# A vision-transformer tower with attention and a routed feed-forward layer, rebuilt around dense fp32 scores, a bias tile written by GpSimd and a ring of banks

## The edit

- The scores are plain fp32 products, one per half of the rows and head, with 32 rows of contraction that hold two neighbouring heads; the queries of even heads have zeros at odd heads and the other way round. The two heads of a unit lie in different row groups of the array. A pair needs 5 query and key chunks instead of 6, with no split.
- GpSimd writes, per unit, a tile with the bias of buckets 0 and 1 (eight multiplications and one addition). VectorE adds bucket 2 in the bank with two masked instructions per head, then two `tensor_tensor_reduce` add the tile, scale by -1/4, write the probabilities' buffer and take the minimum. ScalarE no longer copies the scores.
- The transposed probabilities are not split; the value products are fp32 with 32 output rows, and the two heads of a unit write different column groups of the array into one bank.
- The inverse sums are broadcast and transposed instead of being spread by a product; the projection has 2 chunks of contraction instead of 3.
- The gates are transposed, copied out and then broadcast to 128 partitions by 16 DMAs per pair; gate products and selectors are gone. VectorE does relu and gate of all twelve tiles, ScalarE the square.
- Fixed banks for each kind of work become: three for scores, one for values, one for the second product, and three in a ring that all other products take in a fixed order. The schedule is given in half steps (one head each).

```diff
-                for half in range(2):
-                    nc.tensor.matmul(at, queries[both, g, rows], k[both, 0, g, keys], start=True, stop=False)
-                    last = nc.tensor.matmul(at, queries[high_rows, g, rows], k[high_rows, 1, g, keys], start=False, stop=True)
+                for half in range(2):
+                    for e in range(2):
+                        n = head_of(U, e)
+                        chunk, key_chunk = (n % 2, 0) if n < 8 else (2, 1)
+                        first = n // 2 * SLOT if n < 8 else n % 2 * 64 + (n - 8) // 2 * SLOT
+                        slot = slice(first, first + SLOT)
+                        last = nc.tensor.matmul(SCORE[(2 * U + e) % SCORE_BANKS][0:HALF, half * TOKENS:(half + 1) * TOKENS],
+                                                queries[slot, buf, chunk, rows], k[slot, buf, key_chunk, keys],
+                                                start=True, stop=True)
...
-            def bias(U, e):
-                for i, m in enumerate((2, 1, 0)):
-                    for half in range(2):
-                        nc.vector.scalar_tensor_tensor(out=sc[:, half, lo:hi], in0=masks[:, half, m, lo:hi],
-                            scalar=diff[:, 2 * img + half, at:at + 1], in1=sc[:, half, lo:hi], op0=ALU.mult, op1=ALU.add)
-            def row_max(U, e):
-                nc.vector.tensor_reduce(neg_max[:, U % PROB_BUFS, e, :], probs[:, U % PROB_BUFS, e], AX.X, ALU.max, negate=True)
+            def bias_and_max(N):
+                sc = SCORE[N % SCORE_BANKS]
+                for half in range(2):
+                    lo, hi = window(half, 2)
+                    cols = sc[0:HALF, half * TOKENS + lo:half * TOKENS + hi]
+                    nc.vector.scalar_tensor_tensor(out=cols, in0=wide_masks[:, half, lo:hi],
+                        scalar=diff[:, pair % 2, 2 * img + half, at:at + 1], in1=cols, op0=ALU.mult, op1=ALU.add).then_inc(biased, 1)
+                if e == 0:
+                    dve.wait_ge(bias_ready, U + 1)
+                for half in range(2):
+                    dve.wait_ge(biased, 2 * N + half + 1)
+                    nc.vector.tensor_tensor_reduce(out=probs[:, N % PROB_BUFS, half, :], in0=cols,
+                        in1=bias_tile[:, U % TILE_BUFS, e, half, :], scale=-(HD ** -0.5), scalar=3.0e38,
+                        op0=ALU.add, op1=ALU.min, accum_out=low[:, N % PROB_BUFS, half:half + 1]).then_inc(max_ready, 1)
...
-            def low_probs(U, jt):
...
+            def bias_of(U):
+                for e in range(2):
+                    for half in range(2):
+                        pool.tensor_scalar(own_tile[:, buf, e, half, :], ident[0:HALF, 0:HALF], diff[...], None, ALU.mult)
+                for e in range(2):
+                    for half in range(2):
+                        lo, hi = window(half, 1)
+                        last = pool.tensor_scalar(bias_tile[:, buf, e, half, lo:hi], near_masks[:, half, lo:hi],
+                                                  diff[...], None, ALU.mult)
+                pool.tensor_tensor(own_cols, own_cols, own_tile[:, buf], ALU.add).then_inc(bias_ready, 1)
...
-                terms = [(e, jt, part) for e in range(2) for jt in range(2) for part in (probs_th, probs_tl)]
-                for i, (e, jt, part) in enumerate(terms):
-                    last = nc.tensor.matmul(bank[OUT][:, 0:TOKENS], v[:, 2 * img + jt, 2 * hp + e, :],
-                                            part[:, U % 2, jt, e * TOKENS:(e + 1) * TOKENS], ...)
+                for jt in range(2):
+                    for e in range(2):
+                        n, at = head_of(U, e), SLOT * out_tile(U, e)
+                        last = nc.tensor.matmul(OUT[at:at + SLOT, 0:TOKENS], v[:, 2 * img + jt, n * SLOT:(n + 1) * SLOT],
+                                                probs_t[:, (2 * U + e) % PROBT_BUFS, jt, :], ...)
...
-                nc.tensor.matmul(bank[gate_bank(f, i)][:, 0:PT], expert_sel[:, i, :], comb_t, start=True,
-                                 stop=True).then_inc(gate_ready, 1)
+            def gates(f):
+                for e in range(EXPERTS):
+                    sp.dma_start(gate[:, whole, :], source.unsqueeze(1).to_broadcast([1, 128, PT])).then_inc(gate_in[whole], 16)
+                    sp.dma_start(gate[rows, part, :], source.unsqueeze(1).to_broadcast([1, 64, PT])).then_inc(gate_in[part], 16)
...
+        def ring(*key):
+            return RING[RING_NO[key] % RING_BANKS]
+        def bank_free(engine, *key):
+            n = RING_NO[key]
+            if n >= RING_BANKS:
+                engine.wait_ge(ring_free[n % RING_BANKS], n // RING_BANKS)
...
+            for at in range(FIRST, LAST):
+                S, odd = divmod(at, 2)
+                if not odd and 0 <= S + 1 < ALL_UNITS:
+                    scores(S + 1)
+                if not odd and 0 <= S - 1 < ALL_UNITS:
+                    values(S - 1)
+                if 0 <= S < ALL_UNITS:
+                    probs_transposed(2 * S + odd)
+                for task in planned(at):
...
```

More of the change, by code:

```diff
@@ L63 @@
[L63 to L83, removed]
+Q_CHUNKS, K_CHUNKS = 3, 2
+QK_COLS = 128 * (Q_CHUNKS + K_CHUNKS)
+QK_ORDER = (0, 3, 1, 2, 4)
+QK_PRODUCTS = len(QK_ORDER)
+HEADS_OF = ({0: ((0, 2), (1, 3), (4, 6), (5, 7), (8, 10), (9, 11)),
+             1: ((4, 6), (5, 7), (0, 2), (1, 3), (8, 10), (9, 11))})
@@ L86, in buckets @@
+SHARED_AT, LOGT_AT, ROUTE_AT, KEEP_AT, GT_AT = (8, 9), 9, 10, 12, 13
+FC_AT = tuple(15 + i for i in range(RT))
+Y0_AT = (15, 15) + tuple(17 + i for i in range(RT))
+Y1_AT = (29, 29, 30, 31, 31, 32, 33, 33, 34, 35, 35, 36, 37, 37)
+Y1_LAST = Y0_AT
+FC_LOW_AT = tuple(1 + i for i in range(7))
+LAST = LATER * (PAIRS + 1) + 8
 def buckets():
@@ L103, in unit @@
 def unit(U):
[L105 to L126, removed]
@@ L129, in spread_out, with head_of @@
[L129 to L148, removed]
+    return U // UNITS, U % UNITS // (UNITS // 2), U % (UNITS // 2)
+def head_of(U, e):
+    return HEADS_OF[unit(U)[1]][unit(U)[2]][e]
@@ new lines, in out_tile, with y_order, planned @@
+def out_tile(U, e):
+    n, img = head_of(U, e), unit(U)[1]
+    return n // 2 if n < 8 else (n - 8) // 2 + 2 * img
+def y_order(f, b):
+    return (*SHARED_TILES, *range(RT))
+def planned(h):
+    tasks = []
+    for q in range(PAIRS):
+        f, base, next_base = q, LATER * (q + 1), LATER * (q - 1)
+        y1 = Y1_LAST if f == PAIRS - 1 else Y1_AT
+        for n, j in enumerate(y_order(f, 0)):
+            if base + Y0_AT[n] == h:
+                tasks.append(("y", f, 0, n))
+        for n, j in enumerate(y_order(f, 1)):
+            if base + y1[n] == h:
+                tasks.append(("y", f, 1, n))
+        if base + INV_AT == h:
+            tasks.append(("inv", f))
+        if base + INV_T_AT == h:
+            tasks.append(("inv_t", f))
+        for b in range(2):
+            if base + PROJ_AT[b] == h:
+                tasks.append(("proj", f, b))
+        if base + LN2_AT == h:
+            tasks.append(("ln2", f))
+        if base + XN2_AT == h:
+            tasks.append(("xn2", f))
+        if base + X2T_AT == h:
+            tasks.append(("x2t", f))
+        for n in range(2):
+            if base + SHARED_AT[n] == h:
+                tasks.append(("fc", f, SHARED_TILES[n]))
+        if base + LOGT_AT == h:
+            tasks.append(("logt", f))
+        if base + ROUTE_AT == h:
+            tasks.append(("route", f))
+        if base + KEEP_AT == h:
+            tasks.append(("keep", f))
+        if base + GT_AT == h:
+            tasks.append(("gt", f))
+        for i in range(RT):
+            if base + FC_AT[i] == h:
+                tasks.append(("fc", f, i))
+        if LN1_AT.get(q, next_base + LN1_LATER) == h:
+            tasks.append(("ln1", q))
+        if XN1_AT.get(q, next_base + XN1_LATER) == h:
+            tasks.append(("xn1", q))
+        if XT_AT.get(q, next_base + XT_LATER) == h:
+            tasks.append(("xt", q))
+        if max(next_base + PB_LATER, 10) == h:
+            tasks.append(("pb", q))
+        qk, v = QK_AT.get(q, tuple(next_base + at for at in QK_LATER)), V_AT.get(q, tuple(next_base + at for at in V_LATER))
+        for g in range(QK_PRODUCTS):
+            if qk[g] == h:
+                tasks.append(("qk", q, g))
+        for b in range(2):
+            if v[b] == h:
+                tasks.append(("v", q, b))
+        for t in range(TILES):
+            if TOK_AT[q][t] == h:
+                tasks.append(("tok", q, t))
+    for n, at in enumerate(FC_LOW_AT):
+        if at == h:
+            tasks.append(("fc_w", n))
+    if h == FIRST + 3:
+        tasks.append(("bias_w",))
+    return tasks
@@ L151, in vit_kernel, with ring_order @@
+def ring_order():
+    uses = []
+    for h in range(FIRST, LAST):
+        U, odd = h // 2, h % 2
+        if 0 <= U < ALL_UNITS:
+            uses.append(("pt", 2 * U + odd))
+        for task in planned(h):
+            if task[0] in ("tok", "qk", "v", "proj", "fc", "logt", "gt"):
```

(135 more changed lines are left out.)

1270 lines of the change are left out of this document (461 added, 809 removed).

## The program it belongs to

```python
h = patches(x) @ W.T + b                                   # 64 images, 196 tokens of 192 channels
q, k, v = split(layernorm(h) @ qkv_w.T); q *= hd ** -0.5   # 12 heads of 16
bias = take_along_axis(q @ rpe_w, bucket)                  # bucket of a token pair: 0..3, by distance
h = h + softmax(q @ k.T + bias) @ v @ proj_w.T + proj_b
n = layernorm(h)
scores = sigmoid(n @ router_w.T)
idx = top_k(scores + balance_bias, 2)                      # of 8 experts
tw = scores[idx] / (sum(scores[idx]) + 1e-20)
routed = sum over experts of combine * (relu(n @ w1[e]) ** 2 @ w2[e])
out = h + relu(n @ w_fc_sh) ** 2 @ w_proj_sh + routed
```

## Baseline

| | before |
|---|---|
| median of 3 runs | 550.99 us |
| the profiled execution: time of its slowest core | 548.2 us |
| its span in the profile | 548.2 us |
| busy: TensorE, VectorE, ScalarE, GpSimd | 474.7, 408.3, 270.6, 266.6 us |
| the chain that ended last, by engine | VectorE 46%, TensorE 45% |
| its largest lines | VectorE L808 30%, TensorE L1035 15%, TensorE L1257 12% |
| GpSimd TENSOR_TENSOR 98x392, mean (L490) | 1,056 ns |
| GpSimd TENSOR_TENSOR 98x96, mean (L441) | 408 ns |
| cores | 526.6 to 548.2 us, mean granted clock 0.793 to 0.822 |

### One profiled run, no edit

The page is one execution under the profiler, slowest core; times in us unless marked ns, Lnnn a source line. Parts: engine busy times, 40 slices in busy tenths (PEclk is TensorE's granted clock), DMA queues, the critical chain, the costliest instruction groups (busy, mean ns, idle before and its releaser), DMA issues.

```text
span 548.2 us, 7981 instructions; the slowest of 8 cores (526.6 to 548.2 us)
## 1 busy us (share of the span) xinstructions
PE 474.7 (87%) x2578; PEld 381.7 (70%) x2578; DVE 408.3 (74%) x1028; ACT 270.6 (49%) x853; POOL 266.6 (49%) x291
## 2 busy tenths in 40 slices
PE   8794967977875999997989989979968799998997
PEld 6663856855764777785968767858857578775776
DVE  1549999999999997849599998494899981533122
ACT  0146655776573664464466765454646554121111
POOL 4223866565463453364483655363756267331121
PEclk9895978985585655596988995877979599986799
DMA  7950100000000000000000000000000000000000
GB/s 227 306 204 1 45 23 23 2 1 0 1 2 0 1 1 1 0 1 1 2 1 0 2 2 22 1 1 2 0 1 1 2 22 1 1 0 23 0 1 23
DMA packets 6638, 13.00 MB, mean 24 GB/s; under 512 B 1324, under 2 KB 3472, under 8 KB 6340
## 3 DMA queue, kind: packets, MB, share of 16 engines
q1 hardware_dynamic: 6596, 12.49, 7.5%
HBM read 11.28 MB, written 1.20 MB: 23 GB/s over the span
## 4 chain that ended last, share of the span: by engine, by line
DVE 46%; PE 45%; ACT 2%; issue 2%; SPq 2%; DMA 2%; POOL 1%; DVEq 0%; ACTq 0%
DVE probs L808 30%; PE bank L1035 15%; PE bank L1257 12%; DVE neg_max L816 4%; PE bank L1139 3%; PE bank L1121 3%; DVE xn L751 3%; PE bank L1234 3%; PE bank L1171 2%; DMA x<-in_x 2%; PE bank L1104 2%; PE bank L1049 1%; SPq L377 1%; DVE stats L727 1%; PE bank L1105 1%
## 5 line engine op out<-in xcount | busy, mean ns | idle before, releaser
L808 DVE SCALAR_TENSOR_TENSOR probs<-masks,v_raw,probs 98x140 f32<-98x140 uint8 (+2 forms) x576 | 247.0, 500 | 4.5 <-ACT probs L580 4.4
L490 POOL TENSOR_TENSOR probs_tl<-probs_t,probs_th 98x392 fp32r<-98x392 f32 x96 | 101.2, 1056 | 27.8 <-ACT probs_t L605 23.9
L486 POOL TENSOR_TENSOR probs_th<-probs_t,one 98x392 fp32r<-98x392 f32 x48 | 45.9, 957 | 138.1 <-ACT probs_t L605 138.1
L1257 PE MATMUL bank<-w_out,hid 128*98 128x192 f32 (+1 forms) x448 | 103.5, 388 | 0.0
L588 ACT ACTIVATE probs<-probs,neg_max 98x196 f32<-98x196 f32 x192 | 87.6, 470 | 22.9 <-DVE neg_max L816 22.9
L1257 PEld LDWEIGHTS bank<-w_out,hid 128*98 128x98 f32 (+1 forms) x448 | 83.8, 198 | 12.7 <-issue 9.5
L1035 PE MATMUL bank<-x2t,w_fc 128*128 128x392 f32 (+1 forms) x280 | 86.8, 428 | 0.0
L1121 PE MATMUL bank<-ident,probs 98*98 98x98 f32 x384 | 61.3, 292 | 10.3 <-ACT probs_t L605 7.5
L1139 PE MATMUL bank<-probs_th,v 98*128 98x196 f32 x192 | 58.7, 333 | 13.0 <-ACT o L613 13.0
L1035 PEld LDWEIGHTS bank<-x2t,w_fc 128*128 128x128 f32 (+1 forms) x280 | 55.0, 214 | 19.6 <-issue 19.1
L605 ACT COPY probs_t<-bank 98x392 f32<-98x392 f32 x96 | 47.6, 496 | 39.7 <-PE bank L1121 39.6
(11 more groups left out here) (109 smaller groups left out, 660.7 us busy)
## 6 DMA issues: line engine op xcount, KB each, us to landing
x<-in_x SPq DMA_DIRECT2D x16, 294.0 KB, 7.4
hid<-in_w_fc SPq DMA_DIRECT2D x1, 1792.0 KB, 13.6
w_out<-in_w_out SPq DMA_DIRECT2D x1, 1344.0 KB
out<-x SPq DMA_DIRECT2D x4, 294.0 KB
probs<-in_w_qk SPq DMA_DIRECT2D x1, 768.0 KB, 8.1
w_tok<-in_w_tok SPq DMA_DIRECT2D x1, 576.0 KB, 4.2
h<-in_selectors SPq DMA_DIRECT2D x2, 168.0 KB
w_proj<-in_w_proj SPq DMA_DIRECT2D x1, 288.0 KB
```

Of the source, the lines that this page charges most:

```text
L486: pool.tensor_tensor(probs_th[:, U % 2, jt, :], probs_t[:, jt, :], one[:].to_broadcast([HALF, PT]), ALU.mult).then_inc(probs_high_ready, 1)
L490: pool.tensor_tensor(probs_tl[:, U % 2, jt, :], probs_t[:, jt, :], plain(probs_th[:, U % 2, jt, :]), ALU.subtract).then_inc(probs_low_read ...
L808: nc.vector.scalar_tensor_tensor(out=sc[:, half, lo:hi], in0=masks[:, half, m, lo:hi], scalar=diff[:, 2 * img + half, at:at + 1], in1=sc[: ...
L1257: last = nc.tensor.matmul(bank[Y[b]][0:HALF, (t % 2) * C:(t % 2 + 1) * C], tile[:, t * HALF:(t + 1) * HALF], w_out[0:rows, j, :], start=Fa ...
```

## On the chip

Change in run time: +21.5%.

The rebuilt kernel takes 666.41 us (median of 4 runs, 665.16 to 666.67); the kernel before, with one run more than above, 549.47 us (547.43 to 551.01). The ratio is 1.215 with a 95% interval of 1.208 to 1.222: 117 us slower, where 462 us was forecast. The eight cores lie close together, 658.7 to 664.6 us.

The account below looks back on a forecast made before the run. The prediction took TensorE to bound the attention stretch, with 300 us of work at 92% busy giving 326 us. Start 50, attention 326 and tail 86 summed to 462 us, range 422 to 503.

Parts of the forecast that it names:

- the price of the gate transfers: Tail and attention: gate transfers replace gate products in the tail; no duration of their own was given in either stretch.
- the start and the tail: Before and after the attention stretch: both stay near their old length, 50 and 86 us.
- VectorE no longer paces the attention: Attention stretch: masked additions and maximum fall from 296 to 163 us, leaving VectorE about 230 us busy.
- TensorE in the attention stretch: Attention stretch: TensorE's busy time falls from 354.6 to 265 to 330 us, taken as 300; at 92% busy, 326 us long.
- The value products: TensorE, attention: 384 unsplit fp32 instructions at 0.23 us take 89 us one after another, less if two heads overlap.
- the scores: TensorE, attention: grow from an estimated 60 us to 89 us, or stay if two heads in different row groups overlap.
- the prediction's terms: TensorE, attention: from 354.6 us, value products and scores change, and gate products, two splats and a query chunk save about 30.
- GpSimd's tiles should fit under a unit: Attention stretch: GpSimd's small tiles should fit within the time of a unit of heads; no size given.
- The sum: Whole kernel: start 50, attention 326 and tail 86 us make 462 us.
- The strongest way to slower: Attention units: GpSimd's nine instructions, slowed VectorE and the bank ring keep units above 8.8 us, about 565 us; slower 0.06.
- The ring: TensorE, attention: three banks in fixed order hold TensorE, one of three causes together keeping a unit above 8.8 us.

## Afterwards

### Why the prediction was wrong

The forecast was 462 us, the result 666 us. The step that failed is the price of the gate transfers. The prediction kept the start and the tail at their old length "since the tail loses gate products and gains gate transfers", and in the attention stretch it gave the transfers no term at all. They had no duration in any row of before, and they were put at nothing without a reason. In the rebuilt kernel the stretch of the attention, from 50 us to the last value product, took 452 us where 326 were forecast, and the tail behind it 163 us where 86 were forecast; these two misses make 203 of the 204 us.

**What the main cause is.** The sixteen transfers per pair of images copy each row of gates from a single partition of on-chip memory to 128 or 64 partitions. They run at 26.9 GB/s, 58 ns per row, so a pair's gates take 90 us and the four pairs' 360 us; landing takes 22 us from issue, and VectorE stood idle for 285 us before its gated tiles. Since every engine of this kernel works through one schedule in order, scores, exponentials and transposes of the current pair stood behind a gate of the pair before: in one unit VectorE waited 12.3 us for a gate, and TensorE stood idle for 8.8 us behind it. With the rows read from 128 different partitions, all else equal, the kernel took 447.0 us; with the gates passed through device memory 449.2 us; with the gates spread by TensorE products, which add 48 us to TensorE's busy time, 494.6 us. So the transfers' single source partition costs 217 to 219 us of the 666, more than the whole loss of 117 us.

**VectorE no longer paces the attention: right, and over-priced.** The four instructions per head were forecast at 163 us; with the readout of the minimum they took 60.7 + 61.2 + 15.8 = 138 us, where the six masked additions and the maximum had taken 296 us. In the attention stretch VectorE was busy 174 us, where about 230 were forecast.

**TensorE in the attention stretch, forecast at 300 us and 92% busy: right in its mechanism, and near 326 us partly by luck.** The value products were priced at up to 89 us in a row; they took 50.5 us, and the scores 54.1 us. 384 instructions of 393 ns mean fit into 50.5 us of busy time, 0.13 us each, while the second product's fill 0.25 us each (448 in 110.3 us) with nearly as many columns, 192 against 196. This fits two heads that run together in different column groups; no run had the same instructions one after another. In the rebuilt kernel TensorE was busy 313 us in the stretch, at a granted clock of 0.77. With the gates through device memory it was busy 282 us at 0.88, and the stretch was 325 us long, 87% busy. So the forecast length of 326 us came out of two misses that cancel: less work, helped by a clock that the prediction did not let rise from the 0.76 of before, and more idle time. (With both pairs of heads overlapping in full the prediction's terms give 354.6 - 113.6 + 44.5 - 30 = 256 us of TensorE's work, not the 265 of its lower end.)

**GpSimd's tiles should fit under a unit: nearly right, but never sized.** Nine instructions per unit (a unit is two heads of one image) take (101.8 + 105.0 + 48.7) / 48 = 5.3 us; the two GpSimd durations on record for the kernel before, 408 and 1,056 ns, would have given an estimate of 8 x 0.408 + 1.056 = 4.3 us. That is below the 6.8 us of a unit (326 / 48), but from 70 to 170 us, in the first pair of images, GpSimd was 94% busy with this and its other work, and over the kernel VectorE waited 35.7 us for the tile. Leaving the tile out after two units saved 37 us once TensorE spread the gates, and 28 us with the transfers.

**The sum.** With the gates through device memory the kernel took 449 us, inside the range of 422 to 503 around 462: start 50, attention 325, tail 71 us, against 50 + 326 + 86. (The tail of the kernel before was 88 us long, not 86.)

**The strongest way to slower named the wrong thing.** It had GpSimd's nine instructions, VectorE slowed beside them and the ring of three banks holding each unit, at 565 us. Taking the tile away left 638 us. VectorE was not slowed beside GpSimd: its masked addition took 362 ns with the tile being written and 362 ns without, the fused instruction 356 ns both times. The ring stays untested, as no run took it away; with ring and schedule kept but the gates through device memory TensorE was idle for 71 us of 446 in all, and the ring can have at most a part of that.

### What to carry to other kernels

A transfer has a price by where its rows are read, not only by its bytes: before a broadcast from one partition is put on a path, take 58 ns for each 1,568-byte row as measured here, and compare this with a trip through device memory (6.9 us to landing) or a product. An operation new to a kernel needs a term of its own in the sum, and if nothing in the trace gives its size, the range has to be as wide as that ignorance. When all engines walk one schedule in order, a side input that comes late stalls the main work behind it: VectorE's wait of 12.3 us for one gate held TensorE for 8.8 us.

### What the hardware showed that was not expected

- The sixteen DMA engines were over 80% busy while moving 27 GB/s: a busy share of DMA is no measure of bytes. With the same packets from 128 partitions the busy time of the queue fell from 338 us (50.9% of 664.6) to 73 us (16.3% of 445.2).
- The stalls went with a lower TensorE clock as well. The same 2,474 instructions had 425.1 us of busy time at a granted clock of 0.769 with the stalls, and 375.2 us at 0.889 without; the second product's instructions took 394 and 347 ns. A granted clock between the two levels of 1.2 and 2.4 GHz is a mean over time spent at each. With the gates through device memory it was 0.97 from 270 to 370 us, where TensorE was 94% busy: nearly always the upper level. In the rebuilt kernel it was 0.69 from 170 to 270 us, where TensorE worked 60% of the time. The Trainium skill, page "TensorE: Matmul & The Clock Gate", Part 1, says that the gate follows how busy the array has been; these two stretches agree. In the kernel before, the busy share of a stretch does not tell the clock:

```profile
150.00:250.00 100.00, 89.00 (x446) 69.86 (x442) 85.25 (x218) 56.58 (x180) 50.78 (x56) 0.64 0.00 1
```

TensorE was 89% busy there at a granted clock of 0.64, and why is not shown.

- GpSimd's power of 98x32 elements took 5,449 ns, that of 98x4 elements 1,035 ns, where its addition of 98x392 takes 1,014 ns: the square root of the gates that the rebuild put on GpSimd is the dearest single instruction on that engine.
